# Cross-attention and FFN block: the first layer norm replaced by centred query weights and a scaled epsilon

**Trace summary.** The page is one execution under the profiler, slowest core; times in us unless marked ns, Lnnn a source line. Parts: engine busy times, 40 slices in busy tenths (PEclk is TensorE's granted clock), DMA queues, the critical chain, the costliest instruction groups (busy, mean ns, idle before and its releaser), DMA issues.

```text
span 518.5 us, 6374 instructions
## 1 busy us (share of the span) xinstructions
PE 417.6 (81%) x2096; PEld 268.0 (52%) x2096; DVE 335.7 (65%) x930; ACT 283.2 (55%) x529; POOL 127.6 (25%) x146
## 2 busy tenths in 40 slices
PE   1616787899679989997779999997899899889656
PEld 1313353456346756664356656574357656545524
DVE  5796356458975685659966685479845866752423
ACT  3214254437556496638556587457374776486143
POOL 6453000101731122204432303216221304102210
PEclk9956599799989999999989999999799999999858
DMA  7005105010500105200502032302302050100101
GB/s 251 1 10 111 43 1 123 4 53 3 123 3 31 55 13 112 96 3 1 123 1 84 2 81 44 96 2 53 72 1 83 3 124 3 42 3 2 42 0 40
DMA packets 16608, 25.11 MB, mean 48 GB/s; under 512 B 2240, under 2 KB 8768, under 8 KB 16576
## 3 DMA queue, kind: packets, MB, share of 16 engines
q1 hardware_dynamic: 14720, 19.20, 15.2%
q0 software_dynamic: 1040, 3.67, 2.1%
q10 hardware_dynamic: 816, 1.84, 0.9%
HBM read 7.40 MB, written 4.19 MB: 22 GB/s over the span
## 4 chain that ended last, share of the span: by engine, by line
PE 55%; DVE 22%; ACT 14%; DMA 3%; issue 2%; SPq 2%; POOL 0%; POOLq 0%; DVEq 0%; ACTq 0%
PE ps_w L276 8%; PE ps_b L347 7%; PE ps_o L383 5%; PE ps_o L380 4%; ACT e L618 4%; PE ps_a L368 4%; PE ps_w L418 4%; DVE nmax L885 3%; PE ps_w L285 3%; PE ps_w L269 3%; PE ps_w L316 3%; PE ps_w L287 3%; PE ps_w L286 3%; PE ps_w L331 3%; PE ps_a L372 2%
## 5 line engine op out<-in xcount | busy, mean ns | idle before, releaser
L885 DVE TENSOR_REDUCE nmax<-ps_b 128x2 f32<-128x308 f32 x256 | 110.4, 472 | 58.4 <-PE ps_b L347 54.6
L347 PE MATMUL ps_b<-kb,xq 98*128 98x308 f32 x256 | 83.7, 387 | 17.3 <-DVE nmax L885 12.8
L618 ACT ACTIVATE e<-ps_a 128x512 f32<-128x512 f32 x160 | 84.8, 613 | 20.1 <-PE ps_a L372 10.8
L347 PEld LDWEIGHTS ps_b<-kb,xq 98*128 98x128 f32 x256 | 47.2, 197 | 56.3 <-DVE nmax L885 38.1
L368 PE MATMUL ps_a<-xq,kb 102*128 102x512 f32 x128 | 47.4, 452 | 13.9 <-ACT e L618 10.2
L622 ACT ACTIVATE osb<-ps_o 128x512 f32<-128x512 f32 x32 | 19.1, 597 | 51.3 <-PE ps_o L383 51.3
L1084 POOL TENSOR_TENSOR nm<-mv,minus_one 128x4 f32<-128x4 f32 x17 | 3.3, 196 | 168.1 <-DVE mv L803 168.1
L1117 POOL TENSOR_TENSOR qh<-xd,ot 128x1024 fp32r<-128x1024 f32 x7 | 16.5, 2355 | 97.9 <-ACT ot L666 79.2
L901 DVE RECIPROCAL rl<-ps_o 128x16 f32<-128x16 f32 x32 | 8.2, 256 | 46.8 <-PE ps_o L391 46.8
L418 PE MATMUL ps_w<-xk,w 128*128 128x512 f32 x64 | 33.1, 645 | 6.2 <-DVE ql L835 3.2
L368 PEld LDWEIGHTS ps_a<-xq,kb 102*128 102x128 f32 x128 | 23.0, 193 | 28.2 <-ACT e L618 20.3
(11 more groups left out here) (135 smaller groups left out, 888.1 us busy)
## 6 DMA issues: line engine op xcount, KB each, us to landing
xq<-qh SPq DMA_DIRECT2D x64, 128.0 KB, 2.4
x_in<-x SPq DMA_DIRECT2D x9, 512.0 KB, 3.5
xq<-ql SPq DMA_DIRECT2D x32, 128.0 KB, 2.4
out<-rt POOLq DMA_DIRECT2D x7, 512.0 KB, 3.4
w<-weights ACTq DMA_DIRECT2D x1, 1024.0 KB, 9.7
xq<-ct SPq DMA_DIRECT2D x64, 8.0 KB
cx<-context SPq DMA_DIRECT2D x4, 154.0 KB, 3.5
w<-weights ACTq DMA_DIRECT2D x1, 512.0 KB, 5.2
```

Of the source, the lines that this page charges most:

```text
L347: pe.matmul(ps_b[:, u % 2, 0:2 * M].rearrange("p (a m) -> p a m", a=2), xq[0:ROW_MAX, par, g, P * j:P * j + P], kb[0:ROW_MAX, t // 2 % 2, ...
L618: nc.scalar.activation(e[:, n % 10, :], ps_a[:, n % 3, :], ACT.Exp).then_inc(e_ready, 1)
L885: dve.tensor_reduce(nmax[:, u // 2, 2 * (u % 2):2 * (u % 2) + 2], ps_b[:, u % 2, 0:2 * M].rearrange("p (a m) -> p a m", a=2), AX_X, ALU.ma ...
```

**Old kernel.**

| what | value |
|---|---|
| median of three runs | 522.39 us (522.05 to 524.24) |
| the profiled execution's own time | 520.33 us |
| its span | 518.5 us |
| granted TensorE clock, mean | 0.932 of full speed |
| PE / PEld busy | 417.6 us (81%) / 268.0 us (52%) |
| DVE busy | 335.7 us (65%) |
| ACT busy | 283.2 us (55%) |
| POOL busy | 127.6 us (25%) |
| chain that ended last | PE 55%, DVE 22%, ACT 14%, DMA 3%, issue 2%, SPq 2% |

**Reference program.**

```python
def _layernorm(x, axis=-1, eps=1e-05):
    return (x - mean(x)) / sqrt(var(x) + eps)

def xattn(x1, x2, Wq, Wk, Wv, Wp, bp, ln_g, ln_b):
    q, k, v = heads(x1 @ Wq.T), heads(x2 @ Wk.T), heads(x2 @ Wv.T)
    q = layernorm_per_head(q, ln_g, ln_b) * SCALE     # (q - mu) * rsqrt(var + 1e-5) * g + b
    k = layernorm_per_head(k, ln_g, ln_b)
    return softmax(q @ k.T) @ v @ Wp.T + bp

x = x + xattn(_layernorm(x), ctx, ...)
x = x + ffn(_layernorm(x), W_r, W_k, W_v, mu_r, mu_k)  # token shift, sigmoid(r) * (relu(k)**2 @ W_v)
```

**Patch.** x is transposed as it was loaded. The query weights, already centred over each head's outputs, are also centred over the inputs: TensorE multiplies them by a matrix of 1/256 and VectorE subtracts the result. VectorE makes `te`, eps * (var + eps) of each token, and uses it as the epsilon of that token's queries. ScalarE's `norm1` and GpSimd's `rstd` of the first norm are gone. The loads of x wait for the readers of their buffer by explicit counts. The padding of the rows of `kb` goes from 6 elements to none.

```diff
-KPAD = M + 6
+KPAD = M
+        mean_of = sb("mean_of", [P, P])
+        te = sb("te", [P, 2, J])
...
             def load_x(t, par):
+                wait(sp, mv1_ready, t - 1)
+                wait(sp, x1t_ready, 2 * (t - 1))
+                wait(sp, xb_ready, t - 1)
                 sp.dma_start(x_in[:, par], x_rows[t]).then_inc(x_landed[par], 16)
...
             def x1_transposed(t):
-                pe.wait_ge(xn1_ready, t + 1)
+                pe.wait_ge(x_landed[t % 2], 16 * (t // 2 + 1))
                 for hf in range(2):
                     free(hf)
-                    transpose_tiles(xn, hf, x1t_ready)
+                    transpose_tiles(x_in[:, t % 2], hf, x1t_ready)
...
             x1_transposed(0)
-            pe.wait_ge(centred, 1)
+            pe.wait_ge(zeroed, 3)
+            pe.wait_ge(centred, 2)
+            for kc in range(KC):
+                last = pe.matmul(ps_b[:, 0, 0:C], mean_of[:, :], w[:, kc, WQ, :], start=(kc == 0), stop=(kc == KC - 1))
+            last.then_inc(wq_mean, 1)
             keys(0)
-            pe.wait_ge(centred, 2)
+            pe.wait_ge(centred, 3)
...
-            def norm1(t, par):
-                normalize_rows(0, t, x_in[:, par], rs1_ready, xn1_ready)
...
-                if prepare:
-                    norm1(t + 2, par)
                 o_copy(t, 3)
...
-            norm1(0, 0)
             x1_copy(0)
...
             keys_stacked(0, 0, 4)
-            norm1(1, 1)
...
-            def guess(steps, heads_):
+            def guess(steps, heads_, t):
                 v, h, y, squares = (qst[:, s, heads_] for s in (0, 1, 2, 4))
-                steps.then(dve.tensor_scalar(v, squares, 1.0 / D, EPS, ALU.mult, ALU.add))
+                if heads_.stop > QH:
+                    last = dve.tensor_scalar(qst[:, 0, QH:QH + KH], qst[:, 4, QH:QH + KH], 1.0 / D, EPS, ALU.mult, ALU.add)
+                if heads_.start < QH:
+                    by_token = (qst[:, s, 0:QH].rearrange("p (j h) -> p j h", h=H) for s in (0, 4))
+                    v_q, squares_q = by_token
+                    dve.wait_ge(te_ready, t + 1)
+                    last = dve.scalar_tensor_tensor(v_q, squares_q, 1.0 / D,
+                                                    te[:, t % 2, :].unsqueeze(2).broadcast_to([P, J, H]),
+                                                    ALU.mult, ALU.add)
+                steps.then(last)
...
                 row_statistics(0, t, x_in[:, par], mv1_ready)
+                dve.wait_ge(mv1_ready, t + 1)
+                dve.tensor_scalar(te[:, par, :], mv[:, 0, :, 1], EPS, EPS * EPS, ALU.mult, ALU.add).then_inc(te_ready, 1)
...
                 last.then_inc(centred, 1)
+            dve.wait_ge(wq_mean, 1)
+            dve.wait_ge(centred, 2)
+            for kc in range(KC):
+                last = dve.tensor_tensor(w[:, kc, WQ, :], w[:, kc, WQ, :], ps_b[:, 0, 0:C], ALU.subtract)
+            last.then_inc(centred, 1)
...
-                if prepare:
-                    rstd(0, t + 2, mv1_ready, rs1_ready, p1_steps)
                 if finish:
                     output(t - 1)
...
             steps.then(pool.memset(cx[:, :, M:2 * P], 0.0))
+            steps.then(pool.memset(mean_of[:, :], 1.0 / C))
...
-            rstd(0, 0, mv1_ready, rs1_ready, p1_steps)
...
-            rstd(0, 1, mv1_ready, rs1_ready, p1_steps)
             rounds(one_round)
```

More of the change, by code:

```diff
@@ L161, in xattn_ffn @@
         kt_ready, kt_copied = sems("kt_ready kt_copied")
-        mv1_ready, rs1_ready, xn1_ready, x1t_ready, x1t_copied = sems("mv1_ready rs1_ready xn1_ready x1t_ready x1t_copied")
+        mv1_ready, te_ready, wq_mean, x1t_ready, x1t_copied = sems("mv1_ready te_ready wq_mean x1t_ready x1t_copied")
         q_ready, q_squared, q_steps, qn_ready = sems("q_ready q_squared q_steps qn_ready")
@@ L176, in xattn_ffn @@
         mv2_ready, rs2_ready, xn2_ready, x2t_ready, x2t_copied = sems("mv2_ready rs2_ready xn2_ready x2t_ready x2t_copied")
-        ln1_steps, ln2_steps, p1_steps, p2_steps, xk_begun, xr_begun, xk_ready, xr_ready = sems(
-            "ln1_steps ln2_steps p1_steps p2_steps xk_begun xr_begun xk_ready xr_ready")
+        ln1_steps, ln2_steps, p2_steps, xk_begun, xr_begun, xk_ready, xr_ready = sems(
+            "ln1_steps ln2_steps p2_steps xk_begun xr_begun xk_ready xr_ready")
         k2_ready, relu_ready, kact_ready, kact_copied, kact_split = sems(
@@ L182, in xattn_ffn @@
             "r_ready tanh_ready gate_ready kv2_ready gated out_ready stored xn2_half_ready last_ready last_stored")
-        ZEROED = 14
+        ZEROED = 15
         Q_STEPS = 10
@@ L969, in one_round @@
                     maxima(m + 1, 4, 5)
-                    guess(steps, heads_)
+                    guess(steps, heads_, t + 1)
                     maxima(m + 1, 6, 7)
@@ L1030, in _ @@
             heads_ = slice(QH, QH + KH)
-            guess(steps, heads_)
+            guess(steps, heads_, 0)
             refine(steps, heads_)
```

**Estimate beforehand.** It took VectorE and TensorE alternating on score units to bound the rounds, and a serial chain from aux to VectorE the start. 522.4 + 0.7 (rounds) + 0.8 (start) - about 0.6 (ScalarE, GpSimd earlier) = 523.3 us, range 519.3 to 527.0.

**Outcome.** New time over old: 1.0145, so slower.

The changed kernel took 531.21 us (526.32 to 532.76, four runs) against 522.45 us for the kernel before beside it: a ratio of 1.0145, with an interval of 1.0075 to 1.0215. It is slower by 8.8 us of medians, against a forecast of no change. The profiled execution is the slowest of the four (532.76 us, span 530.6 us, mean granted clock 0.91); its span is 12.1 us longer than the one shown of before.

The account below looks back on a forecast made before the run.

Parts of the forecast that it names:

- The normalization off ScalarE: In each round, removing ScalarE's normalization of x, 2.06 us per round, was to give about 0 us back for seven rounds.
- VectorE's small operations in the rounds: In each round, epsilon row and second small guess operation, near 0.2 us each, were to add 0.7 us over the launch.
- the narrower key rows: The unpadded rows of `kb` were put at 0.
- The two matrix products: At the start, two matmuls of 256 columns ahead of the keys, about 0.25 us each, were to add 0.5 us.
- The subtraction pushes VectorE's setup from 10.5 to 14: At the start, setup pushed to about 14, GpSimd's earlier memsets no longer slowing it; whole start taken at +0.8 us.
- the 2.5 us given as the worst: At the start, VectorE was expected ready near the delayed key squares, at worst 2.5 us late.
- GpSimd's `rstd` lay off the chain: GpSimd's `rstd` of the first norm, some 1.7 us, was said to lie off the chain.

**Why the prediction was wrong.**

The main cause of the 8.8 us: the second centring of the query weights was put in the middle of VectorE's setup. VectorE idled 3.61 us for TensorE's mean, its memsets ended 4.2 us later (21.63 instead of 17.42), and everything that follows in the serial start came 3 us late or more. GpSimd's bias addition, set free by the removal of `rstd`, then cost VectorE 2.1 us more. Together the first copy of the score maxima, ScalarE's `ct`, a landmark just ahead of the rounds, came 6.0 us late. With the subtraction moved behind the memsets and the addition held back, the changed kernel (the kernel with both repairs, below) took 522.54 us against 523.74 us before, a ratio of 0.9985 (0.9944 to 1.0026). With the subtraction moved alone it took 526.77 us, with the addition held alone 526.87 us. The kernel before with the second centring added took 528.74 us. These runs show that the two faults of the start together make the loss; how far it grows behind the start differs from profile to profile.

- *The normalization off ScalarE brings nothing, as it ran in slack.* Right. ScalarE was busy 16.8 us less and the idle time before its `osb` copies (those of the attention's output) rose by 18.6 us (51.3 to 69.9 us), waiting for TensorE.
- *VectorE's small operations in the rounds cost 0.7 us.* The right order. In stretches that hold 17 of the 31 steps from one copy of the maxima to the next, each of the four kernels with these operations lost 0.64 to 0.69 us against the kernel before. The kernel before with only the second centring and the unpadded rows gained 0.07 us there. Over the launch that makes some 1.2 us, an estimate by proportion, and puts the narrower key rows near the 0 that was forecast.
- *The two matrix products cost 0.5 us.* Mis-sized. The rows count each of these fp32 products as two, so the "x16" that took 3.69 us were 8 products, and the two new ones are four entries. They took 1.92 us, 0.48 us an entry against 0.23 us in the row the forecast used. That is the pace of half clock, although the profile gives 1.00 as the granted clock there. The products of the keys behind them took 4.39 us instead of 4.84, so that ScalarE's copy of them moved by 0.94 us only (17.31 to 18.25).
- *The subtraction pushes VectorE's setup from 10.5 to 14, but GpSimd's earlier memsets make up for it, and VectorE is ready near the delayed key squares.* **This is the step that failed.** The push was as forecast (14.06). GpSimd's memsets did end early, at 10.23 instead of 15.33. But only VectorE's four tiny operations got shorter by it, from about 1.0 us to 0.17 us each and overlapping one another; the memset of `ks` took 1.42 us in both kernels, and that of `xq` 3.47 us. The values were copied 3.1 us late (21.64 instead of 18.50), past the 2.5 us given as the worst, where their products alone would have made it 0.9 us. The lengths of the memsets had been put down to contention, though no row showed them shorter alone.
- *GpSimd's `rstd` lay off the chain, so removing it is free.* Wrong in a way that a chain does not show. Its waiting for VectorE's statistics was what kept the bias addition of the second block out of VectorE's way. The addition moved from 46.03 to 43.69 us, into VectorE's residuals of the keys, one of which took 2.34 us instead of 0.22, although all the work around it was by then 4 to 6 us later. Holding the addition back, with the subtraction already moved, brought the first copy of the maxima from 56.57 to 54.52 us and the kernel from 526.77 to 522.54 us.
- *Nothing said of the clock.* In round 0 the changed kernel's value products, from 93 to 97 us, fell into a stretch granted 1.2 GHz, half of 2.4 GHz, and took 4.0 us instead of 2.1: another 2.6 us lost. In the four profiles whose first copy came 2.9 us or more late, the 4th copy lost 2.5 to 2.7 us; in the one whose first copy came 0.8 us late it lost nothing (lateness 1.34 at the 3rd, 1.38 at the 4th), as its clock stayed full from 84 to 100 us. With one profile of each kernel, this agrees with an echo of the late start and does not show one.

In the start, the query chain ran behind GpSimd as well: a small VectorE operation of the guess, the start value of the iteration for 1/sqrt, took 2.23 us (32.38 to 34.61) while the first block's addition ran (32.23 to 34.57), and before the change another small one did the same (29.23 to 31.49, addition 29.07 to 31.41). So the doubled length of the query products, 3 us, mostly disappeared behind that addition, and what counted was that the keys' chain, which the addition follows on GpSimd, was 3.1 us late.

The Trainium skill says in its page "GPSIMD Engine Reference", section "Key points", that GpSimd shares its SBUF interfaces with VectorE and contends with instructions in a 2-port mode or with two SBUF inputs. The trace agrees for the residual with two such inputs, 0.22 us alone and 2.34 us beside the addition.

The step of 2.7 us at the 31st copy of the changed kernel's profile does not need the change's faults. A step of 2.4 to 2.7 us stands there also in the profile of the kernel before with the second centring added and in the one with both repairs, which is as fast as before. In all three the granted clock fell to 0.50 in the windows just ahead of that copy; it stayed at 1.00 in the profiles of the kernel before, of the subtraction moved alone and of the addition held alone, which have no such step.

Open: why the clock falls where it does, at 88 to 91 us in four profiles, behind 93 us in the kernel before and not by 100 us with both repairs, and so how much of the loss behind the start is the late start's doing. The kernel before itself ranged from 519.98 to 528.62 us.

**What to carry to other kernels.**

A removed instruction off the critical path may have been what ordered its neighbours: for each wait that goes, ask which instruction behind it on the same engine can now start early, and beside what. In a serial start, put work that waits for another engine last among what its engine still can do; here the same subtraction, moved behind memsets that wait for nothing, and the addition held behind a statistic gave back all of a 1.5% loss (to a ratio of 0.9985, 0.9944 to 1.0026). And a stretch of setup that overlaps another engine's is not shortened by contention leaving it, unless some row shows the same instruction shorter alone.

**What the runs showed of the hardware.**

A small VectorE instruction on tiles in SBUF that runs beside a GpSimd addition of 128x1024 can last until that addition ends, whatever its own size: 64 elements on 26 partitions took 2.34 us instead of 0.22, ending at 46.09 with the addition at 46.02. This holds for the element-by-element operations of the start, not for all: beside a GpSimd operation of the same size in a round of the changed kernel, reading from PSUM, batch statistics and their aggregation ran at their usual length.

```profile
326.48 2.37 POOL L1134 TENSOR_TENSOR qh<-xd,ot 128x1024 fp32r<-128x1024 f32 x1 [18.62 <-DMA xq<-ql]
326.57 0.26 DVE L913 RECIPROCAL rl<-ps_o 128x16 f32<-128x16 f32 x1 [3.85 <-PE ps_o L396]
326.86 0.42 DVE L915 TENSOR_TENSOR on<-ps_o,rl 128x256 f32<-128x256 f32 x1
327.20 1.40 DVE L809 BATCH_NORM_STATS2 st<-x_in 128x6 f32<-128x256 f32 x4
...
328.64 0.17 DVE L813 BATCH_NORM_AGGREGATE mv<-st 128x2 f32<-128x6 f32 x1
```

Nor were large memsets held: VectorE's memset of 2x4096 took 3.47 us both with its first 1.4 us beside GpSimd's memset (before) and alone (after). Four tiny VectorE operations were: beside GpSimd's memset of 128x2048 they took 0.92 to 1.10 us and ended with it, and 0.16 to 0.17 us where it was gone.

TensorE's clock after the same kind of pause differed from run to run. After 2.60 us idle the query products took 3.69 us in the kernel before, at a granted clock of 1.00, and after 2.60 us idle they took 5.38 us in the kernel with both repairs, at 0.55 to 0.59 from 20 to 24 us:

```profile
19.59 5.38 PE L281 MATMUL ps_w<-w,x1t 128*128 128x256 f32 x16 [2.60 <-DVE vr L857]
```
